# Experts of a mixture layer: rows turned and split two units ahead, over a third buffer

## What was changed

TensorE, ScalarE and GpSimd turn, copy and split the rows of unit k + 2 in step k (before, k + 1), and GpSimd starts the gather of unit k + 4 (before, k + 3). The rounded rows, their rest and the weighed rows get a third buffer each, laid over the weights of the shared expert, which are no longer needed then; the gathered rows keep two, and `e_xT` one. TensorE's loop has six units in its body in place of two, so that both the two and the three buffers come round. Units 0 and 1 are turned before step 0, and step 0 turns unit 2 ahead of its gate product.

```diff
+        third_hi = thirds.enter_context(nc.sbuf_tensor("third_hi", [P, H], F32R))
+        third_lo = thirds.enter_context(nc.sbuf_tensor("third_lo", [P, H], F32R))
+        third_y = thirds.enter_context(nc.sbuf_tensor("third_y", [P, H], F32))
...
+        x_hi = [e_xT_hi[:, 0, :], e_xT_hi[:, 1, :], third_hi[:]]
+        x_lo = [e_xT_lo[:, 0, :], e_xT_lo[:, 1, :], third_lo[:]]
+        y_row = [e_y[:, 0, :], e_y[:, 1, :], third_y[:]]
...
# TensorE
-                if not static or k < UNITS - 1:
-                    x_turn(k + 1, 1 - par, loads)
-                up(k, par, 0, *now)
+                if not static or k < UNITS - 2:
+                    x_turn(k + 2, j % 2, loads)
+                up(k, j % 3, 0, *now)
...
-            step(0, 0, 16)
+            x_turn(1, 1, 16)
+            step(0, 0, 32)
             step(1, 1, 32)
             pe.wait_ge(down_added, 1 + NT + 2)
-            with pe.Fori(1, UNITS // 2) as r:
-                for half in range(2):
-                    step(r * 2 + half, half, (r + half) * 16 + 16)
-            step(UNITS - 1, 0, 0)
+            with pe.Fori(0, (UNITS - 5) // 6) as r:
+                for j in range(2, 8):
+                    step(r * 6 + j, j, r * 48 + ((j + 2) // 2 + 1) * 16)
+            for k in range(UNITS - 3, UNITS):
+                step(k, k, ((k + 2) // 2 + 1) * 16)
...
# ScalarE
-                if k > 1:
-                    act.wait_ge(eu_ready, 1 + k - 1)
+                if k > 2:
+                    act.wait_ge(eu_ready, 1 + k - 2)
                 f(e_xT[:], TX[:], ACT.Copy)
-                f(e_xT_hi[:, par, :], TX[:], ACT.Copy).then_inc(exT_copied, 1)
+                f(x_hi[k % 3], TX[:], ACT.Copy).then_inc(exT_copied, 1)
...
-                if k > 1:
-                    act.wait_ge(scattered, (k - 1) * 16)
-                f(e_y[:, par, :], YO[:], ACT.Identity, scale=t_w[:, k:k + 1], bias=zero[:]).then_inc(ey_taken, 1)
+                if k > 2:
+                    act.wait_ge(scattered, (k - 2) * 16)
+                f(y_row[k % 3], YO[:], ACT.Identity, scale=t_w[:, k:k + 1], bias=zero[:]).then_inc(ey_taken, 1)
...
-                if k < UNITS - 1:
-                    x_copy(k + 1, 1 - par)
+                if k < UNITS - 2:
+                    x_copy(k + 2, par)
...
# GpSimd
             split_rows(0)
             gather(2)
+            split_rows(1)
+            gather(3)
             for k in range(UNITS):
-                if k < UNITS - 1:
-                    split_rows(k + 1)
-                if k + 3 < UNITS:
-                    gather(k + 3)
+                if k < UNITS - 2:
+                    split_rows(k + 2)
+                if k + 4 < UNITS:
+                    gather(k + 4)
                 if k:
                     split_hidden(k - 1)
                 hidden_of(k)
```

## The program it belongs to

```python
B, L, H, I, E, K = 4, 512, 512, 352, 16, 2
x = x + scan_layer(ctx, layernorm(x), ...)          # not touched by the change
xn = layernorm(x).reshape(B * L, H)
scores = softmax(xn @ gate_w.T)
topk_w, topk_idx = top_k(scores, K)
combine = sum(one_hot(topk_idx, E) * topk_w[..., None], axis=1)
gu = einsum('th,ehj->etj', xn, w_gate_up)
h = silu(gu[..., :I]) * gu[..., I:]
y = einsum('eti,eih,te->th', h, w_down, combine)
x = x + y + swiglu(xn @ shared_gate_up) @ shared_down
```

## Where the time went without the edit

| what | value |
|---|---|
| median of three runs | 1017.74 us |
| the profiled execution: its own time, its span | 1014.99 us, 1013.2 us |
| TensorE matmuls busy | 889.7 us, 88% |
| VectorE busy | 821.0 us, 81% |
| GpSimd busy | 744.4 us, 73% |
| ScalarE busy | 530.7 us, 52% |
| granted TensorE clock, mean | 0.933 of full |
| TensorE busy in 720 to 920 us | 38.1 to 39.0 us of each 40 |
| VectorE busy in 720 to 920 us | 33.6 to 36.5 us of each 40 |
| GpSimd busy in 720 to 920 us | 31.2 to 35.1 us of each 40 |

### One profiled run, no edit

The page is one execution under the profiler, slowest core; times in us unless marked ns, Lnnn a source line. Parts: engine busy times, 40 slices in busy tenths (PEclk is TensorE's granted clock), DMA queues, the critical chain, the costliest instruction groups (busy, mean ns, idle before and its releaser), DMA issues.

```text
span 1013.2 us, 16673 instructions
## 1 busy us (share of the span) xinstructions
PE 889.7 (88%) x4352; PEld 654.0 (65%) x4353; DVE 821.0 (81%) x1348; ACT 530.7 (52%) x1001; POOL 744.4 (73%) x465
## 2 busy tenths in 40 slices
PE   6787556679999899998999999989999999999994
PEld 2233244556666566665666666679988899888993
DVE  5788899999999899989999647668989889898000
ACT  2767834455666566656666322235544455444541
POOL 1535699899999899998995201148877889778873
PEclk9778765699999999999999999999999999999997
DMA  6467832382226612482220500265668676675333
GB/s 200 163 252 292 329 116 94 124 304 83 80 84 244 245 60 73 145 325 82 67 83 31 189 32 21 89 210 153 179 179 222 154 233 183 178 223 101 73 62 42
DMA packets 70259, 151.94 MB, mean 150 GB/s; under 512 B 7601, under 2 KB 24881, under 8 KB 64578
## 3 DMA queue, kind: packets, MB, share of 16 engines
q1 hardware_dynamic: 59682, 126.78, 36.2%
q0 software_dynamic: 10528, 24.65, 12.2%
HBM read 112.61 MB, written 38.80 MB: 149 GB/s over the span
## 4 chain that ended last, share of the span: by engine, by line
PE 47%; DVE 18%; issue 16%; POOL 7%; DMA 6%; ACT 3%; SPq 1%; DVEq 1%; POOLq 0%; ACTq 0%
PE bank L710 9%; PE bank L827 6%; PE bank L829 6%; PE bank L828 6%; PE bank L729 5%; DVE bank L1465 4%; PE bank L647 4%; DMA m_u<-u_scratch 4%; DVE gs L1479 3%; PE bank L576 3%; POOL dbu L1271 2%; DVE e_gu_lo L1630 2%; DVE e_gu_hi L1629 2%; POOL g_p L1287 1%; DVE p_acc L1405 1%
## 5 line engine op out<-in xcount | busy, mean ns | idle before, releaser
L1271 POOL TENSOR_TENSOR dbu<-bcs,m_w 128x2048 f32<-128x2048 f32 x64 | 296.7, 4637 | 19.6 <-DMA u_scratch<-p_u 8.5
L1000 ACT ACTIVATE bank<-m_dt,c_a 128x512 f32<-128x512 f32 x256 | 171.8, 686 | 166.8 <-DVE gs L1479 166.5
L1465 DVE TENSOR_TENSOR_SCAN bank<-bank,dbu 128x512 f32<-128x512 f32 x192 | 231.0, 1224 | 11.1 <-ACT bank L1000 7.3
L710 PE MATMUL bank<-ws_gu,f_xnT 128*128 128x352 f32 x576 | 188.3, 466 | 2.2 <-ACT f_hT L1022 1.9
L647 PE MATMUL bank<-ident,gs 128*128 128x128 f32 x768 | 133.7, 307 | 50.4 <-DVE gs L1479 43.7
L647 PEld LDWEIGHTS bank<-ident,gs 128*128 128x128 f32 x768 | 97.9, 156 | 104.0 <-DVE gs L1479 82.2
L827 PE MATMUL bank<-e_gu_hi,e_xT_hi 128*128 x376 | 130.4, 347 | 8.5 <-POOL e_xT_lo L1332 8.3
L710 PEld LDWEIGHTS bank<-ws_gu,f_xnT 128*128 128x128 f32 x576 | 104.3, 193 | 47.4 <-issue 3.1
L1479 DVE TENSOR_TENSOR gs<-bank,bcs 128x512 f32<-128x512 f32 x192 | 128.7, 678 | 0.0
L829 PE MATMUL bank<-e_gu_hi,e_xT_lo 128*128 x376 | 122.3, 325 | 0.0
L828 PE MATMUL bank<-e_gu_lo,e_xT_hi 128*128 x376 | 122.2, 325 | 0.0
(11 more groups left out here) (183 smaller groups left out, 1689.1 us busy)
## 6 DMA issues: line engine op xcount, KB each, us to landing
bcs<-bc_scratch SPq DMA_DIRECT2D x32, 1024.0 KB, 9.4
e_gu<-in_wgu SPq DMA_DIRECT2D x16, 1408.0 KB, 9.4
e_dn<-in_wdn SPq DMA_DIRECT2D x16, 512.0 KB
p_x<-in_x SPq DMA_DIRECT2D x4, 1024.0 KB, 6.8
u_scratch<-p_u SPq DMA_DIRECT2D x4, 1024.0 KB, 4.3
silu_z_scratch<-p_sz SPq DMA_DIRECT2D x4, 1024.0 KB, 5.6
dt_scratch<-p_dt SPq DMA_DIRECT2D x4, 1024.0 KB, 4.9
m_dt<-dt_scratch SPq DMA_DIRECT2D x16, 256.0 KB, 3.5
```

Of the source, the lines that this page charges most:

```text
L710: last = mm(dst[:, 0:I], lhs[t], ws_gu[:, t, off:off + I], start=t == 0, stop=t == KH - 1)
L1000: f(HS[k % RING_H][:], m_dt[:, q % 2, :], ACT.Exp, scale=c_a[:, q, n:n + 1]).then_inc(exp_done, 1)
L1271: g.tensor_tensor(part_, Bs[:, gr * GRP:(gr + 1) * GRP, :], w, ALU.mult).then_inc(dbu_ready, 1)
L1465: v.tensor_tensor_scan(to, h, dbu[:, n, :], 0.0, ALU.mult, ALU.add).then_inc(scan_done, 1)
```

## Forecast, written ahead of the run

The prediction took TensorE to bound the experts' stage, with VectorE almost level. On 1017.74 us, 5.6 us lost at the start less 4.0 us of hidden waits gave 1019.3 us, between 1011 and 1026.

## Timing with the edit

Slower: a run takes 0.67% more time than it did.

The changed kernel takes 1023.63 us (median of 20 runs, 1018.09 to 1029.73), the kernel before 1016.62 us (median of 20, 1010.66 to 1023.19). The ratio is 1.0067, with a 95% interval of 1.0048 to 1.0086: 7.0 us slower by the medians. The execution profiled after took 1018.09 us, the fastest of its 20, so the two profiles stand closer together (spans of 1016.3 and 1013.2 us) than the medians do.

A forecast was written before the change was run, and what follows sets the result against it.

The forecast's parts named there:

- The start costs 5.6 us: Start of the experts: unit 0's 5.56 us of matmuls now come after unit 2's gather, so 5.6 us are lost.
- VectorE would follow TensorE: Early in the experts' stage: VectorE waits for a freed ring buffer, so it follows TensorE's delay too; no separate size.
- One unit of lead hides 4.0 us of waits behind the scatters: Experts, 750 to 850 us: TensorE's waits of 2.4 and 1.6 us for the rest of the rows vanish, 4.0 us gained.
- What is saved after 831 us: Late experts: removing the last 3.2 us of waits (850 to 935 us) brings nothing, as TensorE follows just behind VectorE.
- The branches of the longer loop cost nothing: TensorE's loop: growing from two to six units adds branches, priced at nothing.
- The sum: Whole kernel: 5.6 us lost less 4.0 gained is 1.6 us slower, on 1017.74 us: 1019.3 us.
- the likeliest case: Whole kernel: the time stays within 1% of the kernel before, chance 0.84.
- The other side: Experts: the start's stall is made up, all 8 us come back, with a shorter gather; 1012 us; no chance of its own.

## Afterwards

### Why the time came out as it did, and what of the prediction held

The main cause is a wait at the start of the experts. The change turns unit 2's rows ahead of the products of unit 0, on an engine that takes its queue in order, while the gather of those rows is still issued at the same place. TensorE's wait for it grew from 1.57 to 7.78 us. The kernel before with that one wait added, and nothing else, took 1024.34 us against 1016.45 (ratio 1.0065); the whole change took 1023.63 against 1016.62 (1.0067). The change with those rows gathered early, so that TensorE waits for no gather (below: the start-free variant), took 1016.29 us against 1016.45 (0.9991, from 0.9970 to 1.0012).

Point by point:

- **The start costs 5.6 us**, the products of unit 0 that now come behind the gather. The mechanism was right and the size nearly so. Between the two profiles the stage began 0.8 us later, and unit 2 stood 6.7 us later, which leaves 5.9 us. The wait added alone moved the ratio by 0.65%, 6.6 us of 1016.45; with its interval of 0.42 to 0.88% this is 4.3 to 8.9 us and holds 5.6. Part of the difference may be the clock: in the one profile of that kernel, its slowest execution, those products took 6.57 us, with a granted clock of 0.50 for 5.3 us; before, they took 5.56 us. The forecast that VectorE would follow TensorE was right too: its wait for a freed buffer rose from 7.3 to 13.1 us.
- **One unit of lead hides 4.0 us of waits behind the scatters.** This is the step that failed. TensorE's waits for the rest of the rows (the part that GpSimd splits off) did vanish, all 8.3 us of them in the profile. But GpSimd is late behind a scatter with everything, and the rest of the hidden rows, which got no lead, still comes behind the next rows' split and a gather; TensorE waits for that instead. In the start-free variant's profile these waits are 3.9 us up to 831 us, in place of the 4.0. In the changed kernel's own profile, its fastest execution, they are only 1.5 us up to there, and 3.4 us of the start are made up by unit 20; the medians show no such gain. The start-free variant came out 0.9 us better than before by its ratio, with an interval from 3.0 us better to 1.2 us worse, and it also lacks the 1.57 us that the kernel before waits for unit 2's gather. The whole change (1.0067) stands level with the kernel that has the start wait alone (1.0065); their intervals together leave about 3 us either way (an estimate). Whether the lead pays once GpSimd splits the hidden rows ahead of the next rows was not run.
- **What is saved after 831 us, when VectorE last waited for TensorE, is lost at the last expert.** This was right in the profiles. In that of the changed kernel the delay had shrunk to 0.2 us at unit 33 and was 3.5 us again at unit 37, with 2.4 us of waits for VectorE. The start-free variant did the same: from 3.7 us ahead of the kernel before at unit 33 to 0.9 us behind at unit 37, with 3.2 us of such waits. VectorE's own last instruction came 3.5 and 0.9 us later than before, as late as unit 37 in either. But VectorE alone did not keep the lead from paying: with its load cut until it waited 41.0 us for TensorE, the kernel with the lead took 1025.42 us and the one without 1023.38. (GpSimd waits longer for its scatters in both, 41.7 and 39.0 us against 25.9 before, so this is a neighbour of the real case and not the case itself.)
- **The branches of the longer loop cost nothing.** Right, as far as can be measured: the start-free variant keeps the loop of six units at a ratio of 0.9991. Its pauses ahead of turnings that the profile gives to issue are 1.6 us in 2, against 0.8 us in 1 before.
- **The sum.** It forecast 1.6 us slower, 1019.3 us. The measured 1023.63 us is 7.0 us slower and lies inside the range of 1011 to 1026, below the bound of 1% as the likeliest case had it. The missing 5.4 us are, within the noise, the 4.0 us of gain that did not come and about 1 us by which the start was priced low. A wait was also priced at its own length, while at unit 33 of the kernel before the lower clock behind a wait of 1.85 us cost about as much again (an estimate: 10.24 us for a step of 6.72, less the wait). The other side, a stall made up and 8 us back, did not happen.

The estimate of the gather's time deserves a word. The Trainium skill (DMA: Bandwidth & Descriptors, section Anatomy of one DMA — SWDGE (gpsimd) path) fits a DMA of GpSimd as about 2.0 us plus its bytes over 436 GB/s; for 128 rows of 2 KB this makes an estimate of 2.6 us. The trace disagrees: from 665.87 to 672.92 us the gather of unit 2 took 7.0 us until TensorE could read it, with 251 GB/s of traffic on the core. The forecast went by the trace of the kernel before, where it was 7.4 us (665.06 to 672.45 us).

### What to carry to other kernels

Before turning one stage of a pipeline earlier, ask at its first iterations what the earlier step must wait for, and what stands behind it in an in-order queue: a prologue that waits for a transfer still issued at its old place costs its whole latency once. A lead helps only if everything that the late engine feeds gets it; when an engine falls behind as a whole (here GpSimd, held by scatters that wait for one another), giving slack to the first thing it owes can move the wait to the second. And an engine that waits for the bottleneck still carries a delay forward, so that a gain behind its last wait is returned where the two meet.

### What the runs showed of the hardware that was not expected

With less work on VectorE (three subtractions of each expert left out) the kernel was slower by 4.9 us (1023.38 against 1018.51 us), with 39.0 us of waits for scatters in place of 25.9.

GpSimd's split of a unit's rows takes 1.28 us before the first scatter and 1.82 to 1.89 us right behind one, in all profiles. The timelines of the changed kernel, and of the kernel before near its end:

```profile
685.55 1.28 POOL L1343 TENSOR_TENSOR e_xT_lo<-e_xT,e_xT_hi 128x512 fp32r<-128x512 f32 x1 [0.38 <-ACT e_xT_hi L1176]
...
692.45 1.65 POOL L1360 DMA_INDIRECT out_rows<-e_y,t_tok  x1
693.54 1.89 POOL L1343 TENSOR_TENSOR third_lo<-e_xT,third_hi 128x512 fp32r<-128x512 f32 x1
```

```profile
940.76 1.60 POOL L1349 DMA_INDIRECT out_rows<-e_y,t_tok  x1 [0.16 <-issue]
941.81 1.87 POOL L1332 TENSOR_TENSOR e_xT_lo<-e_xT,e_xT_hi 128x512 fp32r<-128x512 f32 x1
```

A busy VectorE is not needed for the longer time: in the last lines it has finished its last expert, and the split still takes 1.87 us. The split starts about 1.05 us after a scatter that is put down as 1.60 us long, so the two overlap on the profile's account. A scatter followed by another with little else under way takes some 4.7 to 5.0 us: the last three of the kernel before were issued at 994.05, 998.71 and 1003.67 us.
